# Second convolution summed by accumulating transposes; second expert layer weighs gated rows and sums all experts in PSUM

## The diff under test

In the attention, the cross products of real and imaginary parts are no longer added on VectorE; they are turned by accumulating transposes into the same PSUM. In the convolution every sum over 8 goes through accumulating transposes, the one sum that VectorE reduced is split in halves between VectorE and GpSimd, and the order on the engines is new. In the second expert layer the router's weights are put into a row per expert (as the first layer does already), turned, and spread over the partitions by one matmul per slot; VectorE multiplies each gated unit by them, and all experts are summed in one PSUM bank per tile.

```diff
+    def make_rows(self, pool):
+        E = Layer1.experts
+        shape = [P, E, P]
+        pool.tensor_tensor(self.chosen_row[:, :, :], self.core.ident[:, 0:E].unsqueeze(2).to_broadcast(shape),
+                           self.core.ident[:, E:2 * E].unsqueeze(2).to_broadcast(shape), ALU.add).then_inc(self.rows_done, 1)
...
+        def slot_weights(slot):
+            wait_from(pe, sig.h_done, units_through(slot - 1))
+            pe.matmul(of_unit(n0)[:, :], consts.chosen_row[:, slot - s0, :], cellT[:, :], start=True,
+                      stop=True).then_inc(sig.spread_done, 1)
...
         for unit in units[0:FIRST - 1]:
             hidden_sums(*unit)
+        pe.wait_ge(sig.cell_done, L + 1)
+        for b in range(B):
+            last = pe.transpose(ps_cells[:, b * S:(b + 1) * S], cell[:, b, :], ident[:, :])
+        last.then_inc(sig.turned, 1)
+        hidden_sums(*units[FIRST - 1])
+        pe.wait_ge(sig.cellT_done, L + 1)
         if cfg.biased:
...
+        else:
+            pe.wait_ge(consts.rows_done, 1)
+            slot_weights(s0)
         hidden_sums(*units[FIRST])
         for i, unit in enumerate(units):
             if FIRST < i + AHEAD < len(units):
                 hidden_sums(*units[i + AHEAD])
...
+            if not cfg.biased and unit[1] == NC - 1 and unit[0] < s_end:
+                slot_weights(unit[0] + 1)
             output_sums(*unit)
...
         silu(*units[0])
-        if cfg.biased:
-            act.wait_ge(sig.turned, 1)
-            copy_hi(act, cellT[:, :], ps_cells[:, 0:T]).then_inc(sig.cellT_done, 1)
+        act.wait_ge(sig.turned, L + 1)
+        copy_hi(act, cellT[:, :], ps_cells[:, 0:T]).then_inc(sig.cellT_done, 1)
...
+        for unit in units[0:2]:
+            gate_unit(*unit)
         for i, (slot, c, R, n) in enumerate(units):
-            if not cfg.biased or i >= 2:
+            if i >= 2:
                 gate_unit(slot, c, R, n)
             if i >= 1:
                 gated_lo(*units[i - 1])
-            if cfg.biased:
-                weigh_unit(slot, c, R, n)
+            weigh_unit(slot, c, R, n)
             if c == 0 and s0 < slot <= LAST_SPLIT:
                 ring.split_in_lo(dve, slot + 2)
-            if not cfg.biased and c == NC - 1 and s0 < slot < s_end:
-                weigh_slot(slot - 1)
...
         gated_lo(*units[-1])
-        if cfg.biased:
-            core.add_vector(dve, lambda b: ps_y(s_end, b), tile_ready)
-        else:
-            weigh_slot(s_end - 1)
-            weigh_slot(s_end)
+        core.add_vector(dve, lambda b: ps_y(s_end, b), tile_ready)
...
         def turn(b):
+            pe.wait_ge(cross_set, 1)
             pe.wait_ge(pp_done, b + 1)
             for c in range(DC):
-                last = pe.transpose(ps_p[b][:, c * P:(c + 1) * P], pp[:, b, c * P:(c + 1) * P], ident[:, :])
+                cols = slice(c * P, (c + 1) * P)
+                pe.matmul(ps_p[b][:, cols], pp[:, b, cols], ident[:, :], is_transpose=True, start=True, stop=False)
+                last = pe.matmul(ps_p[b][:, cols], cross[:, b, cols], ident[:, :], is_transpose=True, start=False, stop=True)
...
-            dve.wait_ge(prod_done, b + 1)
-            dve.tensor_tensor(two(pp[:, b, real_and_imaginary]), two(pp[:, b, real_and_imaginary]), cross[:, b, :, :],
-                              ALU.add).then_inc(pp_done, 1)
...
+    ALL, FIRST_HALF, SECOND_HALF = slice(0, CW), slice(0, CW // 2), slice(CW // 2, CW)
+    ON_GPSIMD = ((1, 0, ALL), (1, 1, SECOND_HALF))
+    ON_VECTOR = ((0, 0, FIRST_HALF), (0, 0, SECOND_HALF), (0, 1, ALL), (1, 1, FIRST_HALF))
+    IN_ORDER = (ON_VECTOR[0], ON_VECTOR[1], ON_GPSIMD[0], ON_VECTOR[2], ON_VECTOR[3], ON_GPSIMD[1])
...
+            for i in range(rows.start, rows.stop):
+                last = pe.matmul(ps_o[b][:, c * P:(c + 1) * P], z[:, c * B + b, i, :], ident[:, :], is_transpose=True,
+                                 start=i == 0, stop=i == CW - 1)
```

More of the change, by code:

```diff
@@ L76 @@
     chunks, tail = (128, 128), (128, 128)
-    biased, limit, cells = False, 7.0, None
+    biased, limit, cells = False, 7.0, 2 * 8
 HIDDEN = 256
@@ L1145, in __init__ @@
         self.gate_b = core.sbuf(ctx, "gate_b", [P, Layer0.experts])
+        self.chosen_row = core.sbuf(ctx, "chosen_row", [P, Layer1.experts, P], F32R)
         layers = (Layer0, Layer1)
@@ L1149, in __init__ @@
         self.r_both = [core.sbuf(ctx, f"r_both{k}", [P, DC, 2 * cfg.experts], F32R) for k, cfg in enumerate(layers)]
-        self.loaded, self.picks_loaded, self.hi_done, self.lo_done, self.cell_cleared, self.cell_set = core.sems(
-            "consts_", "loaded picks_loaded hi_done lo_done cell_cleared cell_set")
+        self.loaded, self.picks_loaded, self.hi_done, self.lo_done, self.cell_cleared, self.cell_set, self.rows_done = core.sems(
+            "consts_", "loaded picks_loaded hi_done lo_done cell_cleared cell_set rows_done")
+    def make_rows(self, pool):
[3 more added lines that the diff above has]
+                           self.core.ident[:, E:2 * E].unsqueeze(2).to_broadcast(shape), ALU.add).then_inc(self.rows_done, 1)
     def clear_cell(self, pool):
@@ L1190, in __init__ @@
          self.turned, self.cellT_done, self.spread_done, self.silu_done, self.gated,
-         self.h_done, self.h_hi, self.h_lo, self.first_tile, self.weighed) = core.sems(
+         self.h_done, self.h_hi, self.h_lo, self.first_tile) = core.sems(
              "f_", "xt_done xt_hi xt_lo logits_done exp_in exp_done cell_done turned cellT_done spread_done "
-             "silu_done gated h_done h_hi h_lo first_tile weighed")
+             "silu_done gated h_done h_hi h_lo first_tile")
 def experts(core, ctx, ring, consts, sig, ahead, cfg):
@@ L1216, in experts @@
     ex, left = apart(6, 0, E), apart(7, 0, KE)
-    prob = apart(7, B * KE, E) if cfg.biased else core.sbuf(ctx, tag + "prob", table)
+    prob = apart(7, B * KE, E)
     eight = core.sbuf(ctx, tag + "eight", [P, B, 8])
@@ L1223, in experts @@
     h_l = core.sbuf(ctx, tag + "h_l", [P, SR, T], F32R)
-    if cfg.biased:
[L1225 to L1228, removed]
+    m = core.sbuf(ctx, tag + "m", [P, 2, T])
+    c_h = core.sbuf(ctx, tag + "c_h", table, F32R)
+    cell = core.cell
+    cellT = core.sbuf(ctx, tag + "cellT", [P, T], F32R)
     ps_sums, ps_c, ps_logits, ps_cells = bank[0:4], bank[4:6], bank[6], bank[7]
@@ L1235, in experts @@
     gated_in = (bank[4], D), (bank[5], D)
-    if not cfg.biased:
-        gated_in = (bank[7], 0), (bank[6], D)
     def ps_h(n, R):
@@ L1247, in ps_u, with of_unit @@
         return ps_sums[n % HR][0:R, T:2 * T]
+    def of_unit(n):
+        return ps_c[n % 2][:, 0:T]
     def ps_y(slot, b):
-        if cfg.biased:
[L1253 to L1256, removed]
+        return bank[6 + b][:, 0:D]
     def tensor(pe, fill):
@@ L1285, in unit_weights @@
             wait_from(pe, sig.h_lo, n - 1)
-            pe.matmul(ps_c[n % 2][0:R, 0:T], consts.picked[:, slot, c * P:c * P + R], cellT[:, :], start=True,
+            pe.matmul(of_unit(n)[0:R, :], consts.picked[:, slot, c * P:c * P + R], cellT[:, :], start=True,
+                      stop=True).then_inc(sig.spread_done, 1)
+        def slot_weights(slot):
+            wait_from(pe, sig.h_done, units_through(slot - 1))
+            pe.matmul(of_unit(n0)[:, :], consts.chosen_row[:, slot - s0, :], cellT[:, :], start=True,
                       stop=True).then_inc(sig.spread_done, 1)
@@ L1293, in output_sums @@
             k = slot % ring.SPLIT
-            if cfg.biased:
-                opens, closes = n == n0, n == n_end
-            else:
-                opens, closes = c == 0, c == NC - 1
-                if opens:
-                    wait_from(pe, sig.weighed, slot - s0 - 1)
+            opens, closes = n == n0, n == n_end
             for b in range(B):
                 tile, out = slice(b * S, (b + 1) * S), ps_y(slot, b)
-                own_bank = cfg.biased or slot == s_end
-                clears = opens and (b == 0 or own_bank)
+                clears = opens
                 if cfg.biased and opens:
@@ L1310, in output_sums @@
                                   (ring.out_h[k][0:R, c, :], ring.out_l[k][0:R, c, :]), clears,
-                                  closes and (b == B - 1 or own_bank), skip_group_check=True)
+                                  closes, skip_group_check=True)
                 if n == n_end and b == 0:
@@ L1324, in tensor @@
             hidden_sums(*unit)
-        if cfg.biased:
[L1326 to L1332, removed]
+        pe.wait_ge(sig.cell_done, L + 1)
[4 more added lines that the diff above has]
+        pe.wait_ge(sig.cellT_done, L + 1)
+        if cfg.biased:
             pe.wait_ge(consts.picks_loaded, 16)
@@ L1356, in hidden_hi @@
         def hidden_hi(slot, c, R, n):
-            act.wait_ge(sig.h_done if cfg.biased else sig.gated, n + 1)
+            act.wait_ge(sig.h_done, n + 1)
             wait_from(act, ring.out_done, n - SR + 1)
@@ L1444, in route @@
```

(106 more changed lines are left out.)

1 line of the change is left out of this document (removed).

## The computation

```python
# second attention: products of complex spectra, a cumulative sum over the sequence
qf = l2_normalize(fft(q)); kvf = cumsum(l2_normalize(fft(kv)), axis=1)
x = x + ifft(qf * kvf).real.reshape(B, S, D) @ W_o.T
# second convolution (k and v are the fixed context, q is the normalised x)
out = y + kv * D                       # y: causal convolution of the outer products k_i v_j
x = x + einsum('bijhl,bhil->bjhl', out, q)     # sum over 8 i
# second expert layer: 8 experts, 2 chosen for each token
router_probs = softmax(top_k(x @ Wr, 2))
for e in range(8):
    w_e = where(selected == e, router_probs, 0.0).sum(-1, keepdims=True)
    g = clip(silu(x @ Wg[e]), -7, 7)
    u = x @ Wu[e]
    out = out + ((g * u) @ Wd[e]) * w_e
```

## The kernel as it stood

| | before |
|---|---|
| time, median of 3 runs | 221.68 us (221.44 to 221.74) |
| the profiled execution | 221.08 us |
| its span on the slowest core | 219.0 us |
| TensorE matmul busy | 204.7 us, 93% of the span, 1532 instructions |
| VectorE busy | 159.1 us, 73% |
| GpSimd busy | 135.9 us, 62% |
| ScalarE busy | 124.0 us, 57% |
| granted TensorE clock, both dies | 1.000 |

### Its profile

The page is one execution under the profiler, slowest core; times in us unless marked ns, Lnnn a source line. Parts: engine busy times, 40 slices in busy tenths (PEclk is TensorE's granted clock), DMA queues, the critical chain, the costliest instruction groups (busy, mean ns, idle before and its releaser), DMA issues.

```text
span 219.0 us, 4527 instructions; the slowest of 8 cores (217.4 to 219.0 us)
## 1 busy us (share of the span) xinstructions
PE 204.7 (93%) x1532; PEld 189.1 (86%) x1532; DVE 159.1 (73%) x387; ACT 124.0 (57%) x302; POOL 135.9 (62%) x135
## 2 busy tenths in 40 slices
PE   7589989999899999999899999999989899999994
PEld 7477668999797799899899999998578889999994
DVE  2565946888877498667999998666395866677665
ACT  2546848566784550546756777668634018776431
POOL 1358989678498699592997799786006330865300
PEclk9999999999999999999999999999999999999999
DMA  5990599961960296044355645654400004170001
GB/s 114 282 283 15 193 295 295 273 208 26 264 256 0 68 295 275 1 134 159 134 160 195 209 167 174 211 196 149 144 0 3 0 0 147 45 245 0 1 3 48
DMA packets 13670, 31.03 MB, mean 142 GB/s; under 512 B 2256, under 2 KB 6736, under 8 KB 13264
## 3 DMA queue, kind: packets, MB, share of 16 engines
q1 hardware_dynamic: 13504, 29.04, 42.1%
q0 software_dynamic: 144, 1.70, 2.2%
HBM read 30.48 MB, written 0.26 MB: 140 GB/s over the span
## 4 chain that ended last, share of the span: by engine, by line
PE 71%; DVE 12%; DMA 6%; POOL 4%; ACT 3%; issue 3%; SPq 0%; DVEq 0%; ACTq 0%; POOLq 0%
PE bank L108 16%; PE bank L110 15%; PE bank L109 15%; DMA a_wo_raw<-in_L_attn_Wo 3%; PE bank L387 3%; DMA a_w_raw<-in_L_attn_W 3%; PE bank L388 3%; PE bank L389 3%; PE bank L1726 3%; PE bank L659 2%; PE bank L482 2%; POOL in_l L124 1%; PE bank L649 1%; DVE a_rc L925 1%; PE bank L1286 1%
## 5 line engine op out<-in xcount | busy, mean ns | idle before, releaser
L124 POOL TENSOR_TENSOR in_l<-in_raw,in_h 128x512 fp32r<-128x512 f32 x26 | 34.7, 1335 | 28.2 <-ACT in_h L120 15.7
L108 PE MATMUL bank<-f_xT_h,in_h 128*128 128x256 f32 (+1 forms) x164 | 46.3, 282 | 0.0
L109 PE MATMUL bank<-f_xT_l,in_h 128*128 128x256 f32 (+1 forms) x164 | 46.2, 282 | 0.0
L110 PE MATMUL bank<-f_xT_h,in_l 128*128 128x256 f32 (+1 forms) x164 | 46.0, 281 | 0.0
L124 POOL TENSOR_TENSOR out_l<-out_raw,out_h 128x512 fp32r<-128x512 f32 x21 | 28.0, 1333 | 8.0 <-ACT out_h L120 8.0
L110 PEld LDWEIGHTS bank<-f_xT_h,in_l 128*128 128x128 f32 (+1 forms) x164 | 30.9, 188 | 0.0
L108 PEld LDWEIGHTS bank<-f_xT_h,in_h 128*128 128x128 f32 (+1 forms) x164 | 30.8, 188 | 0.0
L109 PEld LDWEIGHTS bank<-f_xT_l,in_h 128*128 128x128 f32 (+1 forms) x164 | 30.7, 187 | 0.0
L108 PE MATMUL bank<-out_h,f_h_h 128*128 128x256 f32 (+1 forms) x82 | 23.4, 286 | 0.3 <-issue 0.3
L120 ACT ACTIVATE in_h<-in_raw 128x1024 fp32r<-128x1024 f32 x21 | 22.2, 1056 | 1.8 <-DMA out_raw<-in_L_out 1.8
L120 ACT ACTIVATE f_h_h<-bank 128x256 fp32r<-128x256 f32 (+1 forms) x41 | 15.7, 383 | 12.8 <-DVE bank L1464 12.0
(11 more groups left out here) (214 smaller groups left out, 582.3 us busy)
## 6 DMA issues: line engine op xcount, KB each, us to landing
in_raw<-in_L_in SPq DMA_DIRECT2D x21, 512.0 KB, 3.5
out_raw<-in_L_out SPq DMA_DIRECT2D x21, 256.0 KB, 3.9
taps_sb<-in_taps SPq DMA_DIRECT2D x2, 2048.0 KB, 12.3
a_wo_raw<-in_L_attn_Wo SPq DMA_DIRECT2D x4, 512.0 KB, 8.3
picked<-in_pick POOLq DMA_DIRECT2D x1, 1664.0 KB, 14.0
a_w_raw<-in_L_attn_W SPq DMA_DIRECT2D x4, 384.0 KB, 7.7
a_w_raw<-in_L_attn_W SPq DMA_DIRECT2D x2, 768.0 KB, 7.1
x<-in_x SPq DMA_DIRECT2D x1, 256.0 KB, 2.9
```

What stands on the lines that cost most here:

```text
L108: pe.matmul(out, lh, rh, start=start, stop=False, **more)
L109: pe.matmul(out, lh, rl, start=False, stop=False, **more)
L110: return pe.matmul(out, ll, rh, start=False, stop=stop, **more)
L124: return eng.tensor_tensor(dst, src, hi.bitcast(F32), ALU.subtract)
```

## On the chip

New time over old: 1.0096, so slower.

The changed kernel took 223.99 us in the median of 12 runs (222.52 to 225.41), the kernel before 221.60 us in 12 runs beside it. The ratio is 1.0096 (95% interval 1.0067 to 1.0125), so the change costs 1% (about 2.1 us). Ratios leave out the runs in which one die lagged the other at a lower granted clock, and so can differ from the ratio of two medians.

The account below looks back on a forecast made before the run. TensorE or a short chain behind it was taken to set the end in all three changed stretches. 221.68 - 2.15 + 0.4 + 1.2 + 1.0 + 0.2 + 0.5 = 222.8 us, range 221.2 to 223.8.

Parts of the forecast that it names:

- Attention, forecast +0.4 us: Second attention: four more transposes on busy TensorE, about 0.11 us each, start the filling convolution work later; +0.4 us.
- Convolution, forecast -2.15 us: Second convolution: 48 matmul instructions become 32 transposes behind GpSimd's work, ending about 174.9 instead of 177.1; gives back 2.15 us.
- TensorE's added instructions, forecast +1.2 us: Second experts: TensorE has no slack, so eight weight matmuls and two transposes add 1.2 us.
- Taking VectorE's multiply-adds away: Second experts: removing VectorE's 0.88 us per slot buys nothing, as TensorE has no slack.
- The start of the layer, forecast +1.0 us: Second experts: late weights and ScalarE work ahead of unit 1's copy make TensorE wait about 1.0 us before second output sum.
- VectorE's split behind each weighing, forecast +0.2 us: Second experts: the split behind each weighing costs perhaps 0.2 us more.
- The end, forecast +0.5 us: Second experts' end: after the last gate, a 0.43 us weighing and its place behind another subtraction exceed the slack; +0.5 us.
- The strongest alternative: Second experts: three-unit pipeline hides weighing at both ends, no 1.7 us waits, convolution's gain outweighs added matmuls; 221.1 us; faster 0.22.

## Afterwards

### Why the prediction was right in direction and too small

The forecast was 222.8 us from 221.68, a loss of 1.1 us; the change cost 1.0% (ratio 1.0096, interval 1.0067 to 1.0125), about 2.1 us, and the median of 223.99 us lies at the upper end of the stated range, 223.8. On cores with the full TensorE clock the time from the second attention's first transposes to the end rose by 1.9 us, from 65.8 to 67.7.

**The main cause.** The second expert layer takes 41.2 us behind its router where it took 37.6. Multiplying by the router's weights ahead of the second product puts a chain of steps (weight matmul on TensorE, weighing on VectorE, high part on ScalarE, low part on VectorE) ahead of TensorE's output sums, and TensorE waits for it where the layer starts and where it ends. With the weight matmuls still issued but the multiplication left out of the kernel, the layer took 38.6 to 38.7 us and TensorE no longer waited: 2.5 of the 3.6 us are that chain, and the rest is TensorE's added work. The attention and convolution give back 1.7 us, which does not pay for it.

**Attention, forecast +0.4 us for four more transposes.** Right: the convolution's first product started 17.26 us after the attention's first transposes instead of 16.87. The addition taken off VectorE bought nothing: in the kernel before, the last one ended 0.7 us ahead of the transposes that read it, and TensorE had other matmuls ahead of them.

**Convolution, forecast -2.15 us.** Right: 48 instructions became 32 at the same pace, GpSimd's first product was the one waited for, and the step gave 2.1 us. The new attention and convolution with the old expert layer took 0.69% less than the kernel before (ratio 0.9931).

**TensorE's added instructions, forecast +1.2 us.** Right: a slot takes 4.38 us instead of 4.24, one matmul more. With the multiplication left out, the net cost of the ten instructions was 1.0 to 1.1 us. Taking VectorE's multiply-adds away was forecast to buy nothing, and VectorE was in fact hardly relieved: sixteen multiply-adds of 0.48 us went, and sixteen weighings and two last additions of 0.42 us each came.

**The start of the layer, forecast +1.0 us before the second output sum.** Right in size, in part by luck: that wait measured 0.65 us, and the 1.0 us is reached only with a wait of 0.22 us before the first output sum, which the forecast did not name, and 0.08 us behind each. The cause named, ScalarE's 1.05 us split ahead of the second unit's copy, makes about half of that wait: with the split moved behind the copy it fell to 0.30 us, and the rest stays with the chain.

**VectorE's split behind each weighing, forecast +0.2 us.** It did not appear: TensorE has no gap in the middle of the layer.

**The end, forecast +0.5 us: the term that was mis-sized.** It measured 1.4 us. The forecast followed only the last unit, whose wait came as said (0.43 us). It missed the unit before it. In the last slot the weight matmul comes one output sum, 0.7 us, ahead of its use, while the chain behind it takes 1.8 us, and the hidden sums that cover this in every other slot are used up. That wait is 0.95 us. With this one matmul issued earlier, into a bank already free, it fell to 0.40 us and the stage from 67.7 to 67.1 us.

The terms as measured (+0.4, -2.1, +1.2, +1.0, 0, +1.4) sum to 1.9 us, which is the rise of the stage. The remaining 0.2 us of the whole lie within the interval. The strongest alternative that was stated, a pipeline three units deep that hides the weighing at both ends, fails there: the pipeline hides the weighing only in the middle of the layer. That the granted clock falls on some cores does not explain the loss: cores at full clock show 67.6 to 67.8 us, in the first profiled run of the changed kernel and in one of a second set, in which 28 of 32 core records were at the lower clock. Whether the change makes the fall likelier was not settled.

The Trainium skill, page "PSUM — Partial Sum Buffer", section "PSUM bank collisions raise a hardware error", says that two engines must not use one bank in the same partitions at once. In this kernel the weights share a bank with the gated rows of each slot's first unit, and each weight matmul waits until VectorE has weighed the whole slot before, so that unit's rows have been read and the old weights are no longer needed. No run here shows such a collision.

### What to carry to other kernels

A pipeline that is full in its middle hides a longer chain there and shows it at both ends, so count the chain separately where the filling work starts and where it runs out. An operation that feeds the last stage should be issued by when its consumer chain needs it, not where it falls in the regular order: moving one matmul gave 0.6 us. Rearranging work on an engine that isn't the bottleneck (here VectorE, whose sixteen multiply-adds of 0.48 us gave way to sixteen weighings of 0.42) buys nothing if it puts even one instruction per slot on the engine that is.

### What the runs showed of the hardware

Float32 transposes can be accumulated in PSUM at the pace of plain ones, 0.11 us for 128x128, half of what a float32 matmul with the identity costs in its two instructions (0.234 us, from 48 instructions in 5.62 us).

A float32 subtraction of VectorE on 128x512 took 0.68 us alone and 1.51 us when it began inside a 1.30 us subtraction of GpSimd (192.08 to 193.38). Its end, 193.93, lies 0.55 us behind GpSimd's, so it seems to have waited rather than shared. The same trace, of core 0 with both high parts of the fourth slot made behind the second unit's copy, has the other order too: GpSimd began 0.05 us behind VectorE and took 1.81 us instead of 1.30:

```profile
187.77 0.69 DVE L124 TENSOR_TENSOR in_l<-in_raw,in_h 128x512 fp32r<-128x512 f32 x1
...
187.82 1.81 POOL L124 TENSOR_TENSOR in_l<-in_raw,in_h 128x512 fp32r<-128x512 f32 x1 [10.07 <-ACT in_h L120]
```

The Trainium skill, page "SBUF — State Buffer", section "SBUF: two separate sides", calls the port pair of the two engines an exclusive lock that VectorE wants when it has two inputs in SBUF and GpSimd reads SBUF too; the trace agrees, in both orders. In this kernel one split of ScalarE, moved behind a copy, brought the two subtractions together and cost TensorE a wait of 0.74 us.

The clock of TensorE fell in pairs of cores. Windows of the changed kernel, core 4 (us, busy time and count of each engine, granted clock, DMA share and rate):

```profile
180.00:185.00 5.00, 5.00 (x44) 5.00 (x43) 2.46 (x18) 3.00 (x8) 0.00 (x0) 1.00 0.44 161
185.00:190.00 5.00, 4.64 (x35) 4.34 (x34) 3.59 (x10) 3.58 (x8) 2.26 (x2) 0.85 0.00 0
190.00:210.00 20.00, 20.00 (x153) 20.00 (x152) 11.00 (x28) 10.84 (x25) 10.91 (x9) 0.81 0.23 79
```

TensorE had been busy without a gap for 5 us before the clock fell. In 20 us at 0.81 core 4 did 153 matmuls; in the same 20 us core 6 did 171 at 1.00, which is the 2.4 GHz level; 0.81 lies between it and the 1.2 GHz one. The stage behind the router took 44.3 us on the fallen cores 4 and 5 instead of 41.2. Cores 6 and 7 of the same die kept 1.00. The Trainium skill, page "TensorE: Matmul & The Clock Gate", section "Seeing it yourself", tells of a current limiter with a clock of 13/16, 0.81 of full speed, for a whole die; the level agrees with the trace, but here the measurement shows pairs within a die.
